# One exponential for four heads where two blocks of scores share a pair of PSUM banks

**Profiler page.** One profiled execution on the slowest core, in us unless ns is written; L12 is line 12 of the kernel. 1 busy time (PEld: TensorE's weight loads), 2 busy tenths in 40 slices (PEclk: granted clock), 3 DMA queues, 4 the chain that ended last, 5 costly groups with the idle time before them and its releaser, 6 DMA issues.

```text
span 331.6 us, 6146 instructions
## 1 busy us (share of the span) xinstructions
PE 302.4 (91%) x2306; PEld 131.1 (40%) x2306; DVE 162.2 (49%) x426; ACT 286.5 (86%) x410; POOL 57.5 (17%) x56
## 2 busy tenths in 40 slices
PE   2977999999999999999999999999999998979784
PEld 1633232333333222232323323333232567878563
DVE  6853243276633040311351461353713396999885
ACT  8548999989999999999899999998999488963782
POOL 5897000000040000000000110100000052811540
PEclk9999999999999999999999999999999999999999
DMA  7444443444464400000030000000000000000004
GB/s 212 118 114 98 103 140 96 104 110 88 108 199 104 103 2 0 2 0 2 0 112 17 2 1 2 0 2 0 2 1 2 0 3 0 3 0 2 0 0 131
DMA packets 14291, 16.45 MB, mean 50 GB/s; under 512 B 2513, under 2 KB 9041, under 8 KB 14161
## 3 DMA queue, kind: packets, MB, share of 16 engines
q1 hardware_dynamic: 14256, 16.01, 18.7%
HBM read 6.56 MB, written 2.62 MB: 28 GB/s over the span
## 4 chain that ended last, share of the span: by engine, by line
ACT 34%; PE 32%; DVE 16%; issue 13%; DMA 2%; POOL 1%; SPq 1%; DVEq 0%; ACTq 0%
ACT probs L532 23%; PE ps L1168 14%; PE ps L1139 10%; ACT x L532 8%; PE ps L993 4%; DVE stats L657 2%; ACT parts_last L532 2%; PE ps L1006 2%; DVE scr L916 2%; DMA x<-in_x 2%; DVE scr L905 1%; ACT scr L541 1%; POOL rstd L424 1%; DVE x L891 1%; DVE scr L930 1%
## 5 line engine op out<-in xcount | busy, mean ns | idle before, releaser
L532 ACT ACTIVATE probs<-ps 128x1024 f32<-128x1024 f32 (+5 forms) x223 | 169.0, 860 | 9.2 <-PE ps L1139 8.1
L1139 PE MATMUL ps<-qr,kr 64*128 64x512 f32 (+6 forms) x592 | 108.6, 420 | 7.2 <-ACT probs L532 4.2
L1168 PE MATMUL ps<-probs,vaug 128*9 128x512 f32 (+5 forms) x892 | 97.5, 495 | 1.1 <-DVE probs L856 1.1
L1139 PEld LDWEIGHTS ps<-qr,kr 64*128 64x128 f32 x592 | 49.3, 184 | 122.6 <-ACT probs L532 80.2
L856 DVE TENSOR_TENSOR probs<-probs,cs 128x512 f32<-128x512 f32 x60 | 41.3, 689 | 97.3 <-ACT probs L532 97.1
L424 POOL TENSOR_TENSOR rstd<-veps,neghalf 128x4 f32<-128x4 f32 x16 | 17.1, 1066 | 194.5 <-DVE veps L663 194.5
L532 ACT ACTIVATE x<-ps 128x1024 f32<-128x1024 f32 (+6 forms) x47 | 41.7, 950 | 0.1
L993 PE MATMUL ps<-w,scr 128*128 128x128 f32 x288 | 37.1, 280 | 2.6 <-DVE scr L877 1.1
L993 PEld LDWEIGHTS ps<-w,scr 128*128 128x128 f32 x288 | 34.4, 192 | 7.9 <-DVE scr L877 2.4
L532 ACT ACTIVATE parts_last<-ps 128x1024 f32<-128x1024 f32 (+5 forms) x26 | 24.1, 965 | 2.7 <-PE ps L1139 2.5
L1168 PEld LDWEIGHTS ps<-probs,vaug 128*9 128x9 f32 x892 | 13.7, 89 | 28.4 <-issue 16.4
(11 more groups left out here) (106 smaller groups left out, 236.5 us busy)
## 6 DMA issues: line engine op xcount, KB each, us to landing
x<-in_x SPq DMA_DIRECT2D x8, 256.0 KB, 3.9
qr<-parts_mid SPq DMA_DIRECT2D x32, 64.0 KB, 2.5
kr<-parts_mid SPq DMA_DIRECT2D x32, 64.0 KB, 2.5
kr<-att SPq DMA_DIRECT2D x16, 64.0 KB, 2.4
qr<-att SPq DMA_DIRECT2D x16, 64.0 KB, 2.6
qr<-parts_last SPq DMA_DIRECT2D x16, 64.0 KB, 2.6
kr<-parts_last SPq DMA_DIRECT2D x16, 64.0 KB, 2.4
out_y<-x SPq DMA_DIRECT2D x4, 256.0 KB, 3.1
```

Of the source, the lines that this page charges most:

```text
L532: nc.scalar.activation(slot[:, 2 * u:2 * u + 2, w0:w1], ps[:, b:b + 2, w0:w1], ACT.Exp).then_inc(exp_done, 1)
L1139: ins = nc.tensor.matmul(ps[:, 2 * (n % 3) + v, w0:w1], kr[kb // TPC][a:a + SIDE, j, P * (kb % TPC):P * (kb % TPC + 1)], qr[unit.c][a:a + ...
L1168: ins = nc.tensor.matmul(ps[32 * v:32 * v + V1, 6 + unit.lane, w0:w1], vaug[:, kb, V1 * h:V1 * (h + 1)], probs_slot(unit)[:, v, w0:w1], st ...
```

**Starting point.**

| what | value |
|---|---|
| median of 3 runs (lowest to highest) | 333.89 us (333.45 to 337.83) |
| the profiled execution: its own time | 333.41 us |
| its span from first to last instruction | 331.6 us |
| granted TensorE clock, mean | 0.998 |
| busy: PE, ACT, DVE, POOL | 302.4, 286.5, 162.2, 57.5 us |
| first exponential starts, last one starts | 24.2 us, 258.2 us |

**Reference program.**

```python
Q = (x @ W_Q.T).reshape(b, s, H, HD).transpose(0, 2, 1, 3)   # K and V alike
attn = einsum('bhqd,bhkd->bhqk', Q, K) / sqrt(HD)
attn = where(causal, attn + slopes[:, None, None] * min(k - q, 0), -inf)
attn = softmax(attn, axis=-1)
out = einsum('bhqk,bhkd->bhqd', attn, V)
```

**Modification.** A unit in which both pairs have the same block, at most 256 columns wide, becomes one step. Its four heads share one pair of banks: pair 0 in columns 0 to 255 of both banks, pair 1 in columns 256 to 511. `score` issues the four matmuls at once where pair 0 of that unit stood, and nothing where pair 1 stood. One exponential reads all four tiles through a pattern of four dimensions and writes the four tiles of the probabilities. The numbering of steps, and with it all counts that wait for steps, follows. Masks, weighing and the order of units stay.

```diff
+        def in_one(unit):
+            return unit.blocks[0] == unit.blocks[1] and unit.blocks[0][2] - unit.blocks[0][1] <= CH // 2
+
+        def steps_with(unit):
+            return unit.step + (1 if in_one(unit) else sum(b is not None for b in unit.blocks))
...
-        STEPS = plan[-1].step + sum(b is not None for b in plan[-1].blocks)
+        STEPS = steps_with(plan[-1])
 
         def step_of(unit, u):
-            return unit.step + (u if unit.blocks[0] else 0)
+            return unit.step + (u if unit.blocks[0] and not in_one(unit) else 0)
...
+                if in_one(unit):
+                    _, w0, w1 = unit.blocks[0]
+                    act.wait_ge(s_done, unit.step + 1)
+                    b = 2 * (unit.step % 3)
+                    nc.scalar.activation(slot[:, :, w0:w1].rearrange("p (u v) q -> p u v q", u=2),
+                                         ps[:, b:b + 2, :].rearrange("p v (u q) -> p u v q", u=2)[:, :, :, 0:w1 - w0],
+                                         ACT.Exp).then_inc(exp_done, 1)
+                    return
...
+                one = in_one(unit)
+                if one and u:
+                    return
                 kb, w0, w1 = unit.blocks[u]
                 n = step_of(unit, u)
                 wait_rows(unit.c, 0, unit.g)
                 wait_rows(kb // TPC, 1, unit.g)
                 pe.wait_ge(exp_done, n + 1)
-                for v in range(2):
-                    a, j = SIDE * v, 2 * unit.g + u
-                    ins = nc.tensor.matmul(ps[:, 2 * (n % 3) + v, w0:w1],
-                                           kr[kb // TPC][a:a + SIDE, j, P * (kb % TPC):P * (kb % TPC + 1)],
-                                           qr[unit.c][a:a + SIDE, j, w0:w1], start=True, stop=True)
+                for pair in range(2) if one else (u,):
+                    c0 = CH // 2 * pair if one else w0
+                    for v in range(2):
+                        a, j = SIDE * v, 2 * unit.g + pair
+                        ins = nc.tensor.matmul(ps[:, 2 * (n % 3) + v, c0:c0 + w1 - w0],
+                                               kr[kb // TPC][a:a + SIDE, j, P * (kb % TPC):P * (kb % TPC + 1)],
+                                               qr[unit.c][a:a + SIDE, j, w0:w1], start=True, stop=True)
                 ins.then_inc(s_done, 1)
```

More of the change, by code:

```diff
@@ L221, in program @@
                 diagonal = all(b and b[0] >= TPC * c for b in blocks)
-                steps_before, masks_before = (plan[-1].step + sum(b is not None for b in plan[-1].blocks),
-                                              plan[-1].masks + plan[-1].masked) if plan else (0, 0)
+                steps_before, masks_before = (steps_with(plan[-1]), plan[-1].masks + plan[-1].masked) if plan else (0, 0)
                 plan.append(Unit(c, g, i, lane, len(plan), last, blocks, diagonal, steps_before, masks_before))
@@ L235, in program @@
         assert all(b.n - a.n >= SCALE for a, b in zip(ends, ends[1:]))
-        STEPS = plan[-1].step + sum(b is not None for b in plan[-1].blocks)
+        STEPS = steps_with(plan[-1])
         def step_of(unit, u):
-            return unit.step + (u if unit.blocks[0] else 0)
-        def steps_with(unit):
-            return unit.step + sum(b is not None for b in unit.blocks)
+            return unit.step + (u if unit.blocks[0] and not in_one(unit) else 0)
         def in_x(unit):
```

**Estimate beforehand.** ScalarE was taken to pace attention's wide blocks, with waits on TensorE's order around narrow units. Savings of 2.7 + 0.9 + 0.1 = 3.7 us took the profiled 333.41 to 329.7, 0.5 more as median: 330.2 us, range 328.3 to 333.4.

**Effect.** Change in run time: -1.4%.

The changed kernel takes 329.71 us (median of six runs, 329.07 to 332.20), the kernel before 334.61 over the six runs that stand beside it (333.45 to 337.83). The ratio is 0.9855 with a 95% interval of 0.9818 to 0.9891: faster beyond its interval, and less than 2%. The profiled execution took 329.40 us with a span of 327.6.

What follows compares the result with a forecast made beforehand.

Steps and rivals of the forecast that it cites:

- Part 1, fewer instructions: ScalarE in attention: 64 exponentials joined into 32, 0.05 us each, 1.6 us if ScalarE had nothing to wait for.
- D: Rival: the exponential with four pieces is slower by 0.05 to 0.1 us, total 331.8 to 333.4 us; chance 0.07.
- Part 2, chunk 0: Ring and TensorE's order in chunk-0 groups: 4.89 us a group against 5.57, 2.7 us in all.
- The loop of 4.89 us: Chunk-0 group: chain of waits from unit a's second exponential to the next group's, through TensorE's scores and weighings, against 5.57.
- four such transitions: Chunk 0: each of the groups (0,0) to (0,3) into the next saves 0.68 us, 2.7 us in all.
- Part 3, the long groups: Nine groups with wide blocks between the narrow ones, eight to sixteen units long: 0.1 us each, 0.9 us in all.
- the second 256 pair comes 0.21 earlier: TensorE in long groups, at its one stall: 0.55 + 0.21 + 0.43 against 0.55 + 0.74, 0.10 us less.
- 0.49 + 0.59 becomes 0.65 + 0.43: TensorE in long groups, scores around the narrower diagonal unit of 128 columns: joining it brings TensorE nothing.
- TensorE's order barely changes: Groups (1,0), (2,0) and (3,0), where the unit behind the last diagonal block has one pair only: 0.1 us for the three.
- A: Rival: only the fixed part comes back, narrow stretches stay bound by TensorE or the mask, 332.3 to 333.9 us; chance 0.19.
- B: Rival: all waits about narrow units go, chunk-0 groups at 4.6, groups of eight at 12.0, total 326.7 us; chance 0.05.
- C: Rival: a joined unit's second pair is held until the first has drained, 0.17 us more each, total 335.6; chance 0.07.

Runs made afterwards that it cites:

- two exponentials: Changed kernel, but each joined unit has two exponentials of two heads again (296 in all), with shared banks, one step and four scores at once kept: 329.57 us, ratio 0.9865.
- early pair: Changed kernel, with both scores of the next group's first unit issued ahead of the weighing in chunk-0 groups: 328.92 us, ratio 0.9833.
- late pair: Changed kernel, but the scores of a joined unit's pair 1 are issued behind the weighing, as before the change: 333.45 us, ratio 0.9959.
- 256 only: Changed kernel, but joining only the 16 narrow units with 256 columns: 332.28 us, ratio 0.9932.
- order only: Kernel before, two steps and two exponentials kept, but a narrow unit's pair 1 scores issued ahead of the weighing: 340.79 us, ratio 1.0177.
- chunk 0 only: Changed kernel, but joining only the 8 narrow units of chunk 0: 332.57 us, ratio 0.9952.
- unequal: Changed kernel, with four more units joined in (2,0) and (3,0), whose pairs have different blocks, both computed at the wider width: 329.05 us, ratio 0.9803.
- by steps: Changed kernel, with each weighing following the score five steps behind the unit's last one, never past the unit three ahead: 328.98 us, ratio 0.982.
- Both additions: Changed kernel, with four different-block units joined and, in chunk 0, both scores of the next group's first unit ahead of the weighing: 327.86 us, ratio 0.9797.

**Why the prediction was right.**

**The time.** Forecast 330.2 us, measured 329.71; against the profiled execution 3.7 us less were forecast and 4.0 measured, and beside its six executions of the kernel before the changed one is 4.9 less. From the first exponential of group (1,3) to the last of attention it was 208.0 us and is now 203.5, 4.5 less, or 4.2 without what (3,3) also does by itself. The terms for these groups (all but two of the nine long ones) made 3.5. In them the term for chunk 0 was 0.8 too large, that for the long groups 0.6 and that for the groups with g = 0 1.0 too small. The rest of the 4.0 wasn't in the forecast: the first group took 0.7 less, which its spread covers, (1,2) 0.1 more, and the time after attention, which I had left at 73 us, went from 73.35 to 74.53. So where the gain comes from was foreseen, a shared place in the ring and one burst of scores; that the sum came out within 0.3 us is luck.

**Part 1, fewer instructions.** The size of the fixed part, 0.05 us, was right: a joined exponential of 1024 elements takes 0.90 from start to start, two of 512 0.49 each. It was worth little: the experiment with two exponentials gives back 0.03 in (2,2), some 0.2 from (1,3) on, and it takes 0.3 less in (1,2). By the Trainium skill (ScalarE: Activation LUTs, What ACT_TABLE_LOAD costs), with 186 ns beside the elements of which 93 overlap, the joining would have made an estimated 3.0 us by itself; the starts here, and that run, don't agree. Four pieces in the pattern cost nothing, so D is out: 0.90 us from start to start, as for one piece, and the kernel with two exponentials of plain patterns has the same groups, (1,2) and (3,3) apart.

**Part 2, chunk 0.** The loop of 4.89 us is the 4.93 measured, step by step, and TensorE is late next as said. ScalarE loses the 0.3 us that were forecast, 0.22 before its second wide exponential (1.14 from start to start instead of 0.92, of which the profile shows 0.11 as idle) and 0.11 behind the last joined one. The mask, ahead of its weighing by 0.1 in the estimate, held none up in these groups. What failed is the count, "four such transitions": 0.64 in each of (0,1), (0,2) and (0,3), 1.9 us, and nothing in (0,0) (5.34 to 5.35). The loop needs a narrow weighing of the group before between scores c and d, 0.33 us, and in front of (0,0) there is one of 512 columns, 0.98: that makes 5.54, and from the second exponential of (0,0) to that of (0,1) it is 5.58, before 5.59. The kernel that joins chunk 0 alone shows that nothing of it arrives in (1,0) either: 10.44, as before.

**Part 3, the long groups: the mis-sized term.** Forecast 0.10 each; measured 0.21 to 0.25 in five of the seven from (1,3) on, 0.04 in (3,1), and in (3,3) 0.05 against the kernel that joins chunk 0 alone: 1.3 us instead of 0.7. In (1,2) 0.07 were lost. I had read there that ScalarE "has work for 12.30 of 12.31 us" and sets the pace; the records hide its waits, and around the narrow units TensorE's order sets it. The step that failed is "the second 256 pair comes 0.21 earlier" and its like for 128, "0.49 + 0.59 becomes 0.65 + 0.43". TensorE's timeline in (2,2) of the changed kernel:

```profile
116.29 0.73 PE L1155 MATMUL ps<-qr,kr 64*128 64x512 f32 x6
116.95 0.62 PE L1184 MATMUL ps<-x,vaug 128*9 128x512 f32 x4
...
119.12 0.67 PE L1155 MATMUL ps<-qr,kr 64*128 64x512 f32 x6
119.72 1.05 PE L1184 MATMUL ps<-probs,vaug 128*9 128x512 f32 x8
```

and the same place before, taken from (1,2) and as long in (2,2), where the unit of 128 has only its first pair ahead of the weighing:

```profile
46.16 0.56 PE L1139 MATMUL ps<-qr,kr 64*128 64x512 f32 x4
46.65 1.04 PE L1168 MATMUL ps<-probs,vaug 128*9 128x512 f32 x8
```

The burst of a 512 and two 128 pairs takes 0.60 to its weighing, not 0.65: the second 128 pair adds 0.11. The 0.16 that I had from the earlier trace rows belong to an opening pair. With the 256 unit the burst takes 0.66 (116.29 to 116.95), where my 0.55 + 0.21 made 0.76: the second 256 pair adds 0.11 too. The two differences, 0.05 and 0.10, are what was missing: with my 0.10 for TensorE they make 0.25 a group, and (2,2) gave 0.24.

**The groups with g = 0: another step that failed.** I wrote that "TensorE's order barely changes", 0.1 us for the three. (1,0), (2,0) and (3,0) gave 0.43, 0.33 and 0.31. The timeline of (2,0), before and after:

```profile
160.53 0.45 PE L1139 MATMUL ps<-qr,kr 64*128 64x272 f32 x4
160.91 0.51 PE L1168 MATMUL ps<-probs,vaug 128*9 128x200 f32 x8
161.36 0.33 PE L1139 MATMUL ps<-qr,kr 64*128 64x128 f32 x2
161.62 0.62 PE L1168 MATMUL ps<-probs,vaug 128*9 128x256 f32 x8
162.17 0.45 PE L1139 MATMUL ps<-qr,kr 64*128 64x400 f32 x2
```

```profile
156.53 0.57 PE L1155 MATMUL ps<-qr,kr 64*128 64x272 f32 x6
157.03 0.94 PE L1184 MATMUL ps<-probs,vaug 128*9 128x200 f32 x16
157.90 0.45 PE L1155 MATMUL ps<-qr,kr 64*128 64x400 f32 x2
```

With the lone pair of 128 gone from between them, two weighings merge into one run of 16 matmuls. From 160.53 to 162.17 it was 1.64 us, from 156.53 to 157.90 it is 1.37: the scores take 0.50 instead of 0.38 + 0.26, the weighings 0.87 instead of 0.45 + 0.55.

**The rivals.** A (only the fixed part comes back) is out by the windows of chunk 0. B (all waits go) didn't come in chunk 0 (4.93, not 4.6), where it needs a shorter order on TensorE, as the early pair showed; in the long groups it was nearer than the forecast (12.0 and 12.2 for groups of eight units, measured 12.08 in (1,3)). C (the second pair held up) is out: in the burst at 119.12 it adds 0.11 us, not 0.33, and the four scores of the joined unit at 74.94 start within 0.17 of each other. The rule in the Trainium skill (TensorE: Matmul & The Clock Gate, What overlaps and what doesn't) would have held up the loads of every joined unit's second pair; this trace doesn't agree. Four loads take 0.30 us there, so those of the second pair run within the matmuls of the first, 0.32 long:

```profile
74.94 0.30 PEld L1155 LDWEIGHTS ps<-qr,kr 64*128 64x128 f32 x4 [0.22 <-ACT x L543]
```

**After attention** the granted clock fell for some microseconds. Windows of the changed kernel:

```profile
288.00:291.00 3.00, 2.53 (x20) 1.91 (x18) 3.00 (x5) 2.10 (x4) 0.74 (x1) 1.00 0.00 0
291.00:294.40 3.40, 2.12 (x12) 2.10 (x13) 2.25 (x7) 1.38 (x3) 0.00 (x0) 0.80 0.00 0
294.40:297.00 2.60, 2.60 (x15) 2.59 (x14) 1.91 (x5) 0.59 (x1) 0.00 (x0) 0.60 0.00 0
```

A granted clock of 0.80 and 0.60 is the mean of time at 2.4 and at 1.2 GHz; ahead of it TensorE was busy for 2.53 of 3.00 us. What the drop costs can be read from the start of VectorE's last addition, counted from the last exponential. It is 70.44 to 70.48 us in the five traces with such a drop (both of the changed kernel, two exponentials, late pair, 256 only) and 69.40 to 69.45 in the nine without: 1.0 us. What follows that addition, the last rows of the output, takes 3.9 to 4.2 us in nine traces and 5.2 to 5.4 in five (order only, chunk 0 only, unequal, early pair, by steps), all without a drop. These two make 73.4 or 74.5 to 74.8 in all. Both additions joined have 73.4, so neither comes with joining as such. But both traces of the changed kernel have the drop and the one of the kernel before hasn't; whether the change brings it on, and why the last rows take longer in some executions, stays open.

**What to carry to other kernels.**

Where a ring of PSUM banks feeds an engine, count what each place holds in time of the engine that reads it: small tiles in full-sized places starve it, and packing two into one place is worth more than the instruction that it saves. Moving work ahead of another piece pays only when it needs no place that is still being read; test the place and the order apart: here the place alone gave everything in the short groups and nothing in the long ones, and the order alone cost time in both. Don't take an engine whose records leave no gap for one that never waits; compare starts. Price an added matmul by what it adds inside its burst, and look for where the removal of a piece lets its two neighbours merge.

**What the hardware showed beside that.**

TensorE's change between scores and weighings costs 0.13 to 0.14 us here, beside the columns: that is what one change less saved in each direction in (2,0), 1.00 to 0.87 for the two weighings and 0.64 to 0.50 for the scores. In a burst an added pair of 128 or of 256 columns cost 0.11 (0.49 to 0.60 and 0.55 to 0.66), though one has half the columns of the other. That is why two weighings in a row, or one burst instead of two, brought more in several groups than I had counted for them.
